# Attention and MoE block on one core: the setup ahead of the first span reordered, with loads on two queues, waits on single constants, and factor maps made transposed by one small product

## The diff under test

Loads: SyncE now issues fk1_w, fk2_w, x of span 0, wk, wq, wv, wo. ScalarE issues fq1_w, fq2_w, the five vectors, the router's bias and weight at its start, and the shared expert's weights only after span 0's input is turned. Factor weights, wq/wk and the rest have a semaphore each.

Waits: VectorE and TensorE wait for the link of the GpSimd chain that they need (ident 2, hblock 5, eps 6, hsrc 7) instead of for the end of the chain. In that chain ones128 is gone, eps_col and hsrc come after hblock, and the 16 increments come behind them.

Factor maps: VectorE spreads the factors over 8 heads on 16 partitions (`spread_f`), TensorE multiplies each with a 16x16 identity, which gives the transposed factor rows on 128 partitions, and one VectorE product with hblock makes `fmap`. The four transposes and the copy behind them are gone.

Order: the four products into `wqk` come as 2, 3, 0, 1, each signalled by itself; two are copied out by VectorE and two by ScalarE, between the steps of the input's norm. The transposes of wv, wo and hsrc, the product for the bias vectors and the clearing of the state (`turn_constants`) come after the transposes of span 0's input. ScalarE loads the root's table at its start (`root_table`).

The diff, cut to its core:

```diff
+IDENT_LINK, HBLOCK_LINK, EPS_LINK, HSRC_LINK = 2, 5, 6, 7
 
 ROUTE_LINKS = 19
-SETUP_LINKS = 21
+SETUP_LINKS = 16
...
-        gsb = sq[0][:].rearrange("p f (h c) -> p (f h) c", c=P)
+        spread_f = sq[0][0:DK].rearrange("p f (h c) -> p (f h) c", c=P)
         fmap = sq[1][:].rearrange("p f (h c) -> p (f h) c", c=P)
         oT = t2("oT", [P, 2, SPAN])
+        rep16 = oT[0][0:DK, 0, 0:P]
...
         @block.sync
         def _(sp):
-            for n, w in enumerate((g["wq"], g["wk"], g["wv"], g["wo"])):
-                sp.dma_start(nat[:, n, :, :], w.rearrange("(r p) d -> p r d", p=P)).then_inc(attn_loaded, 16)
-            for n, w in enumerate((g["fq1_w"], g["fq2_w"], g["fk1_w"], g["fk2_w"])):
-                sp.dma_start(f4[:, n * DK:(n + 1) * DK], w).then_inc(attn_loaded, 16)
-            for n, v in enumerate((g["fq1_b"], g["fq2_b"], g["fk1_b"], g["fk2_b"], g["norm_w"])):
-                sp.dma_start(f4[:, 64 + n:65 + n], v.unsqueeze(1)).then_inc(attn_loaded, 16)
-            sp.dma_start(R["cbias"][:], g["corr_bias"].partition_broadcast(P)).then_inc(attn_loaded, 16)
-            sp.dma_start(wr[:], g["w_router"].rearrange("(k p) e -> p k e", p=P)).then_inc(attn_loaded, 16)
+            def load_weight(n, loaded):
+                w = (g["wq"], g["wk"], g["wv"], g["wo"])[n]
+                sp.dma_start(nat[:, n, :, :], w.rearrange("(r p) d -> p r d", p=P)).then_inc(loaded, 16)
+
+            for n, w in ((2, g["fk1_w"]), (3, g["fk2_w"])):
+                sp.dma_start(f4[:, n * DK:(n + 1) * DK], w).then_inc(factors_loaded, 16)
+            for b in range(B):
+                sp.dma_start(xt[b][:], span(x_rows, b, 0)).then_inc(x_loaded[b], 16)
+            load_weight(1, qk_loaded)
+            load_weight(0, qk_loaded)
+            load_weight(2, attn_loaded)
+            load_weight(3, attn_loaded)
...
-            next_input(0)
...
-            for free in (*xt_turned, *x2_made, *x2nT_stored, *x2_stored, *dispatched, *x2nT_made, score_made,
-                         rank_read, *oT_made):
-                pool.sem_inc(free, FREE)
...
-            link(pool.memset(ones128[:], 1.0))
             link(pool.memset(hblock[:], 1.0))
             keep(hblock[:], [[-DK, 8], [0, DK]], 0, 1)
             keep(hblock[:], [[DK, 8], [0, DK]], DK - 1, -1)
 
+            link(pool.memset(eps_col[:], EPS))
+            link(pool.memset(hsrc[:], 0.0))
+            for free in (*xt_turned, *x2_made, *x2nT_stored, *x2_stored, *dispatched, *x2nT_made, score_made,
+                         rank_read, *oT_made):
+                pool.sem_inc(free, FREE)
...
-            act.wait_ge(attn_loaded, 16 * 15)
...
-            act.wait_ge(consts_made, 1)
-            act.wait_ge(setup_dve, 1)
+            for n, w in ((0, g["fq1_w"]), (1, g["fq2_w"])):
+                act.dma_start(f4[:, n * DK:(n + 1) * DK], w).then_inc(factors_loaded, 16)
+            for n, v in enumerate((g["fq1_b"], g["fq2_b"], g["fk1_b"], g["fk2_b"], g["norm_w"])):
+                act.dma_start(f4[:, 64 + n:65 + n], v.unsqueeze(1)).then_inc(attn_loaded, 16)
+            act.dma_start(R["cbias"][:], g["corr_bias"].partition_broadcast(P)).then_inc(attn_loaded, 16)
+            act.dma_start(wr[:], g["w_router"].rearrange("(k p) e -> p k e", p=P)).then_inc(attn_loaded, 16)
+
+            def load_shared():
...
+            def take_map(m, step):
+                act.wait_ge(setup_pe, step)
+                nc.scalar.activation(wqk[:, m, :, :].rearrange("p k d -> p (k d)"), pg[:, m, :], ACT.Copy)\
+                  .then_inc(setup_act, 1)
...
+            act.wait_ge(const_step, EPS_LINK)
+            root_table()
             input_std(0)
+            take_map(3, 3)
             input_normal(0)
+            take_map(1, 5)
             input_turned(0)
+            load_shared()
+            act.wait_ge(setup_dve, 5)
+            act.wait_ge(consts_made, 1)
...
-            dve.wait_ge(consts_made, 1)
-            link(nc.vector.tensor_copy(rep16[:], bc(ident[0:DK, 0:DK], 1, 8)))
-            link(nc.vector.tensor_scalar(kvmask[:], hblock[:].rearrange("p h d -> p (h d)"), SCALE, None, ALU.mult))
...
+            dve.wait_ge(const_step, IDENT_LINK)
+            link(nc.vector.tensor_copy(rep16.rearrange("p (h d) -> p h d", d=DK), bc(ident[0:DK, 0:DK], 1, 8)))
+            dve.wait_ge(factors_loaded, 64)
+            link(nc.vector.tensor_copy(spread_f.rearrange("p m (h d) -> p m h d", d=DK),
+                                       bc(f4[:, 0:4 * DK].rearrange("p (m d) -> p m d", d=DK), 2, 8)))
+            nc.vector.memset(kT[0][:, 0, 2:3], 0.0).then_inc(setup_dve, 1)
+            dve.wait_ge(const_step, HBLOCK_LINK)
+            dve.wait_ge(setup_pe, 1)
+            link(nc.vector.tensor_tensor(fmap.rearrange("p m (h d) -> p m h d", d=DK),
+                                         bc(pr[:, 0:4 * DK].rearrange("p (m d) -> p m d", d=DK), 2, 8),
+                                         bc(hblock[:], 1, 4), ALU.mult))
+            nc.vector.memset(kT[0][:, 0, 0:1], 0.0).then_inc(setup_dve, 1)
+            dve.wait_ge(const_step, HSRC_LINK)
...
-            nc.vector.memset(kT[0][:, 0, 0:1], 0.0).then_inc(setup_dve, 1)
-            dve.wait_ge(setup_pe, 1)
-            link(nc.vector.tensor_copy(rep[:], pg[:, 0, 0:69]))
-            for m in range(4):
-                link(nc.vector.tensor_tensor(gsb[:, m, :].rearrange("p (h d) -> p h d", d=DK),
-                                             bc(rep[:, m * DK:(m + 1) * DK], 1, 8), hblock[:], ALU.mult))
-            nc.vector.memset(kT[0][:, 0, 1:2], 0.0).then_inc(setup_dve, 1)
-            dve.wait_ge(setup_pe, 2)
-            link(nc.vector.tensor_copy(fmap.rearrange("p m c -> p (m c)"), pg[:, 1, :]))
-            link(nc.vector.tensor_copy(wvT[:].rearrange("p k d -> p (k d)"), pg[:, 2, :]))
-            link(nc.vector.tensor_scalar(woT[:].rearrange("p k d -> p (k d)"), pg[:, 3, :], rep[:, 68:69], None,
-                                         ALU.mult))
-            link(nc.vector.tensor_copy(hexp[:].rearrange("p f c -> p (f c)"), po[0:B * HEADROWS, 0, 0:2 * P]))
-            nc.vector.memset(kT[0][:, 0, 2:3], 0.0).then_inc(setup_dve, 1)
...
+            def take_map(m, step):
+                dve.wait_ge(setup_pe, step)
+                link(nc.vector.tensor_copy(wqk[:, m, :, :].rearrange("p k d -> p (k d)"), pg[:, m, :]))
+                nc.vector.memset(kT[0][:, 0, 1:2], 0.0).then_inc(setup_dve, 1)
+
             input_stats(0)
+            take_map(2, 2)
             input_scale(0)
-            dve.wait_ge(setup_pe, 3)
-            for m in range(4):
-                link(nc.vector.tensor_copy(wqk[:, m, :, :].rearrange("p k d -> p (k d)"), pg[:, m, :]))
+            link(nc.vector.tensor_scalar(kvmask[:], hblock[:].rearrange("p h d -> p (h d)"), SCALE, None, ALU.mult))
+            take_map(0, 4)
+            dve.wait_ge(consts_made, 1)
+            link(nc.vector.tensor_copy(first_row[:], first_i[:]))
+            link(nc.vector.tensor_copy(next_row[:], first_i[:]))
+            link(nc.vector.tensor_copy(g["part_f"][:], g["part_i"][:]))
+            dve.wait_ge(setup_pe, 6)
+            link(nc.vector.tensor_copy(rep[:, 64:69], po[:, 1, 0:5]))
+            link(nc.vector.tensor_copy(wvT[:].rearrange("p k d -> p (k d)"), po[:, 0, :]))
+            link(nc.vector.tensor_copy(hexp[:].rearrange("p f c -> p (f c)"), po[0:B * HEADROWS, 1, P:3 * P]))
+            dve.wait_ge(setup_pe, 7)
+            link(nc.vector.tensor_scalar(woT[:].rearrange("p k d -> p (k d)"), pr[:], rep[:, 68:69], None, ALU.mult))
             nc.vector.memset(kT[0][:, 0, 3:4], 0.0).then_inc(setup_dve, 1)
...
             pe.wait_ge(setup_dve, 1)
-            pe.wait_ge(attn_loaded, 16 * 15)
-            nc.tensor.matmul(pg[:, 0, 0:69], rep16[:].rearrange("p h d -> p (h d)"), f4[:], start=True, stop=True)\
-              .then_inc(setup_pe, 1)
-            for n, bk in ((2, 2), (3, 3)):
-                for k in range(KD):
-                    for r in range(KD):
-                        ins = nc.tensor.transpose(pg[:, bk, (k * KD + r) * P:(k * KD + r + 1) * P],
-                                                  nat[:, n, r, k * P:(k + 1) * P], ident[:])
-            for f in range(2):
-                nc.tensor.transpose(po[0:B * HEADROWS, 0, f * P:(f + 1) * P], hsrc[:, f, :], ident[:])
+            for m in range(4):
+                ins = nc.tensor.matmul(pr[:, m * DK:(m + 1) * DK], spread_f[:, m, :], ident[0:DK, 0:DK],
+                                       start=True, stop=True)
+            ins.then_inc(setup_pe, 1)
+            pe.wait_ge(qk_loaded, 32)
             pe.wait_ge(setup_dve, 2)
-            for m in range(4):
-                ins = nc.tensor.transpose(pg[:, 1, m * P:(m + 1) * P], gsb[:, m, :], ident[:])
-            ins.then_inc(setup_pe, 1)
-            pe.wait_ge(setup_dve, 3)
-            for m in range(4):
+            for m in (2, 3, 0, 1):
                 for k in range(KD):
                     for f in range(2):
```

(51 more changed lines are left out.)

10 lines of the change are left out of this document (1 added, 9 removed).

## What the kernel has to compute

```python
def proj(w):
    return (x @ w.T).reshape(B, L, H, dk).transpose(0, 2, 1, 3)
q, k, v = (proj(wq), proj(wk), proj(wv))
q = (q @ fq1_w.T + fq1_b) * (q @ fq2_w.T + fq2_b)
k = (k @ fk1_w.T + fk1_b) * (k @ fk2_w.T + fk2_b)
# causal linear attention in chunks of 64, per head -> o
o = o * jax.lax.rsqrt(jnp.mean(o * o, axis=-1, keepdims=True) + EPS) * norm_w
return o.transpose(0, 2, 1, 3).reshape(B, L, D) @ wo.T
# x = x + attention(layernorm(x)); x = x + moe(layernorm(x))
# moe: sigmoid router with bias, 4 of 8 groups, 6 of 32 experts, silu(g) * u, plus a shared expert
```

## Baseline

| what | us |
|---|---|
| median of 3 runs | 1147.65 |
| the profiled execution's own time | 1147.26 |
| span of that execution, first to last instruction | 1145.2 |
| first projection of span 0 (TensorE, L897) starts | 29.09 |
| TensorE busy with matmuls | 1061.7 (93%) |
| VectorE, ScalarE, GpSimd busy | 574.0, 375.8, 542.8 |

### Profiler output for the unedited kernel

How to read it: one execution, slowest core, us unless ns; L and a number is a source line. 1 busy time by engine, 2 the same in 40 slices (tenths; PEclk the granted TensorE clock), 3 DMA queues, 4 the chain that set the end, 5 groups by cost and what they waited for, 6 DMA issues and landing times.

```text
span 1145.2 us, 23758 instructions
## 1 busy us (share of the span) xinstructions
PE 1061.7 (93%) x6256; PEld 778.2 (68%) x6257; DVE 574.0 (50%) x1750; ACT 375.8 (33%) x1015; POOL 542.8 (47%) x449
## 2 busy tenths in 40 slices
PE   3999999999999647979999999999999999999998
PEld 3776776777777314547777777777777777777755
DVE  3447676676566524324444444444444444444445
ACT  1444535535444200113333333333333333333310
POOL 2000536437347175204655656566565656665620
PEclk9999999999999777999999999999999999999999
DMA  5213547447347277325666666666666666666678
GB/s 182 89 56 107 167 120 220 132 130 222 123 132 234 74 223 215 120 69 88 102 101 102 103 100 107 102 101 101 101 102 102 101 104 101 104 102 101 93 194 287
DMA packets 140182, 146.41 MB, mean 128 GB/s; under 512 B 13462, under 2 KB 131958, under 8 KB 140150
## 3 DMA queue, kind: packets, MB, share of 16 engines
q0 software_dynamic: 41472, 54.65, 28.8%
q1 hardware_dynamic: 92096, 84.49, 26.3%
q10 hardware_dynamic: 6582, 6.85, 2.3%
HBM read 69.93 MB, written 76.01 MB: 127 GB/s over the span
## 4 chain that ended last, share of the span: by engine, by line
PE 54%; issue 1%; ACT 0%; DVE 0%
PE pb L1631 23%; PE pb L1641 18%; PE pb L1619 4%; PE pb L1651 4%; PE pb L1670 3%; PE pb L1685 2%; ACT xeT L1498 0%; DVE wgu L1591 0%; ACT sg L1511 0%
## 5 line engine op out<-in xcount | busy, mean ns | idle before, releaser
L1484 POOL DMA_INDIRECT acc_d<-ye,token x224 | 349.2, 1559 | 282.2 <-DMA acc_d<-ye,token 119.1
L1631 PE MATMUL pb<-wgu,xeT 128*128 x896 | 304.8, 461 | 2.2 <-ACT xeT L1498 2.2
L253 POOL DMA_INDIRECT rows_d<-xp,slots x192 | 186.3, 970 | 246.8 <-issue 167.4
L1641 PE MATMUL pb<-wd,hT 88*128 x896 | 234.5, 384 | 9.4 <-issue 9.4
L1631 PEld LDWEIGHTS pb<-wgu,xeT 128*128 128x128 f32 x896 | 170.6, 191 | 63.4 <-issue 3.6
L1511 ACT ACTIVATE sg<-pb 128x177 f32<-128x177 f32 x224 | 71.5, 319 | 383.8 <-PE pb L1631 383.8
L1641 PEld LDWEIGHTS pb<-wd,hT 88*128 88x128 f32 x896 | 152.1, 190 | 30.1 <-issue 16.6
L1548 DVE COPY token<-xp 128x1 uint32<-128x1 uint32 x224 | 34.4, 154 | 263.3 <-ACT sg L1511 255.3
L897 PE MATMUL pg<-xnT,wqk 128*128 128x256 f32 x512 | 118.1, 382 | 0.3 <-ACT xnT L536 0.3
L1537 DVE COPY ye<-pb 128x256 f32<-128x256 f32 x224 | 95.0, 424 | 42.8 <-PE pb L1641 25.1
L897 PEld LDWEIGHTS pg<-xnT,wqk 128*128 128x128 f32 x512 | 94.9, 190 | 17.4 <-issue 5.2
(11 more groups left out here) (201 smaller groups left out, 1054.2 us busy)
## 6 DMA issues: line engine op xcount, KB each, us to landing
xp<-rows_d SPq DMA_DIRECT2D x224, 128.5 KB, 2.4
wgu<-acc_d SPq DMA_DIRECT2D x16, 512.0 KB, 8.1
wgu<-in_L_ffn_gate_w SPq DMA_DIRECT2D x16, 352.0 KB
wgu<-in_L_ffn_up_w SPq DMA_DIRECT2D x16, 352.0 KB
wd<-in_L_ffn_down_w ACTq DMA_DIRECT2D x2, 2816.0 KB
rows_d<-pad_row SPq DMA_DIRECT2D x8, 514.0 KB, 11.5
xt<-in_L_attn_x SPq DMA_DIRECT2D x16, 256.0 KB, 3.1
xr<-in_L_attn_x SPq DMA_DIRECT2D x16, 256.0 KB, 3.9
```

Source lines behind the costliest of these rows:

```text
L253: pool.indirect_dma_start(R["rows_d"][:, :], bass.IndirectOffsetOnAxis(ap=R["slots"][:, b * ST + t, k:k + 1], axis=0), R["xp"][p][b][:, t, ...
L1484: pool.indirect_dma_start(acc_d[s % 2][:, :], bass.IndirectOffsetOnAxis(ap=token[s][:], axis=0), ye[z][:], None, compute_op=ALU.add).then_ ...
L1631: ins = nc.tensor.matmul(pb[:, 2 + p, 0:WIDE], xeT[p][:, k, :], wgu[:, bass.ds(e, 1), k, :].rearrange("p o c -> p (o c)"), start=(k == 0), ...
L1641: ins = nc.tensor.matmul(pb[:, 6 + p, 0:D], hT[p][:, k, :], wd[0:MH, bass.ds(e, 1), k, :].rearrange("p o d -> p (o d)"), start=(k == 0), s ...
```

## A guess before measuring

TensorE, busy 93% of 1145.2 us, was taken as the bound, its start delayed by a serial head. Starting the first projection 11.5 earlier gives 1147.26 - 11.5 = 1135.8; 0.4 under the median, so forecast 1136.1, range 1133 to 1142.

## Timing with the edit

New time over old: 0.9897, so faster.

The changed kernel takes 1135.39 us, the median of 6 runs (1132.99 to 1136.3); the kernel before, in 6 runs, 1146.88 (1144.34 to 1149.48). The ratio is 0.9897 with a 95% interval of 0.9879 to 0.9915: 11.5 us faster. The profiled execution has a span of 1133.7 us against 1145.2.

What follows compares the result with a forecast made beforehand.

Steps and rivals of the forecast that it cites:

- Where the time is: Head before the first projection: its start moves from 29.09 to 17.6, 11.5 us earlier, and the shift arrives at the end.
- One sign I had named: After the head: both barriers and the last row come earlier by the same amount as the first projection.
- Landing of wq: Loads in the head: wq issued at 3.2, landing 3.6 later at 6.8, range 6.1 to 7.8.
- Factor maps: Head, beside the weight loads: factors at 3.9, spread 4.7, small products 5.9, masked maps ready at 6.8, upper end 8.5.
- TensorE's two rates: Map products in the head: 3.7 us at the high rate, 7.4 at the low; slow at first, 6.9 to 12.5.
- The dip: Before the first projection: a granted-clock dip of about 3 us costing 1.5, moving its start from 16.5 towards 18.0.
- The input's norm: VectorE and ScalarE beside the map products: statistics done 9.5, map 2 copied 10.2, input normalised by 13.3.
- `turn_constants`: TensorE just ahead of the first projection: transposes, bias product and state clearing take 2.6 us, 5 at the low rate.
- The statistics of span 1's input: Span 0: x for span 1 lands by about 27, needed at 33.0, six us of cover.
- Rival 1: Shared expert's loads on ScalarE stall, ending at 23.6, 4.2 behind the first projection; gain 7.3, time 1140.3, chance 0.09.
- Rivals 2 and 3: 2: gain absorbed in span 0 or at a barrier, 1147.6, chance 0.07; 3: TensorE's low rate outlasts the head, 1161, 0.04.

Runs made afterwards that it cites:

- e1: The changed kernel with VectorE, TensorE and ScalarE again waiting for the end of GpSimd's constant chain instead of single links; 1139.74 us, ratio 0.9926.
- e10: The changed kernel itself, unedited, run again on the same chip beside a variant; 1135.79 us, ratio 0.9899.
- e4: The changed kernel with the router's bias and weight loads moved from ScalarE's start to just before the shared expert's loads; 1134.22 us, ratio 0.9883.
- e9: The changed kernel with four extra 128 KB loads that nothing reads, issued by ScalarE before the shared expert's loads; 1133.27 us, ratio 0.9881.
- e6: The changed kernel with wk and wq issued ahead of x of span 0; 1133.2 us, ratio 0.9862.
- e3: The changed kernel with the factor maps made the old way (rep16 product, masks, four transposes, copy) at the new places and waits; 1134.28 us, ratio 0.9872.
- e5: The changed kernel with 17 unused transposes on TensorE while it waits, 8 before the factor products and 9 before the map products; 1134.94 us, ratio 0.9878.
- e8: The changed kernel with weights before x, 10 idle transposes, early state clearing, and ScalarE's late loads behind span 0's first factors; 1134.39 us, ratio 0.9879.

## Afterwards

### Why the prediction was right, and which of its steps missed

- **Where the time is.** Forecast 1136.1, measured 1135.39; the first projection forecast at 17.6, found at 17.23. The head was the place and its shift arrived: shown by the change itself, 11.9 us in the head and 11.5 in the median, and by e1, where 6.2 us put back into the head gave a median 4.35 higher. One sign I had named did not stand: the barriers were to move by as much as the first projection, and moved by 13.6 and 14.8 in this execution and by 11.0 and 11.4 in e10's.
- **Landing of wq: missed.** The term was 3.2 + 3.6 = 6.8; it was asked for at 3.2 as forecast and landed 5.1 later, at 8.3, beyond my upper end of 7.8. I took the landing of the fourth large load of the earlier trace rows for it without adding what changed around it. The router's small rows are not the cause (e4). The same code landed it 4.8 and 4.3 after its issue in e10 and e9, and the products started at 8.02 and 7.50. Issued before x it landed 3.0 after its issue (e6), so the two x loads ahead of it make 1.3 to 2.1 us. The old head's fourth load also had three ahead and took 3.6; why the new one takes 0.7 to 1.5 more with the same bytes ahead is open.
- **Factor maps: the sum right, the terms not.** Factors 3.17 for 3.9, spread copy 0.41 for about 0.75, four small products 1.85 for 1.2, mask 0.69 for 0.75: ready at 6.6 for 6.8. What I had not foreseen is that with the late wq this branch has 1.7 us of room, so that the maps made transposed bring nothing in this order (e3).
- **TensorE's two rates: right in size, the cause open.** The products took 5.19 against my 5.6, and transposes ran at both rates as in the earlier trace rows. My working for the high rate was off: 5.47 with 3 us at the low rate solves to 4.0 in all at the high one, not to 3.7. The value was right all the same, since in the changed kernel the fast records start 0.11 us apart, 3.6 for 32. The slow start was there: 4 or 5 records in half a microsecond up to 11.2 us and 7 after. The Trainium skill's page "TensorE: Matmul & The Clock Gate" (Part 1) says that an idle array runs at 1.2 GHz and needs sustained work for 2.4. The slow start agrees with it; e5, with TensorE busy from 1.58 on, for the most part with transposes, and slow until 10.7, does not bear it out. The column of the granted clock reads 1.00 through the whole head in every run of the changed kernel and its variants. The first record of the clock in the changed kernel's trace stands at 11.17, where the rate changes, so the 1.00 ahead of it is no reading.
- **The dip: missed.** I added about 1.1 us because the old head had 3 us at granted 0.50. The new head has none: once the fast rate is reached at 11.2, records stay fast to the projections, and the column is 1.00. This and the late wq have opposite signs and cancelled. Without the dip my sum was 16.5; the products started 1.4 later and were 0.4 shorter, the turn and `turn_constants` 0.3 shorter, which gives 17.2. That my 17.6 lies so near the 17.23 is luck.
- **The input's norm:** from the copy of map 2 on each step came up to 1 us later than forecast, normalised by 14.3 for 13.3, since VectorE and ScalarE first copy a map each and so follow wq.
- **`turn_constants`:** 2.6 forecast; from 14.73, where its first weights load, to 17.23 it is 2.5.
- **The statistics of span 1's input:** x was there in time; VectorE went on without a wait at 32.59, 12.0 earlier than in the earlier trace rows.
- **Rival 1, ScalarE's issues: did not come, and wrongly priced.** The four issues ran from 15.05 to 18.05, 3.0 us for my 2.6, and the first bias at 19.25 was released by TensorE. I let a stall past the first projection go through one for one. e4 had VectorE's first factor 3.3 us late and lost 0.4 between the first projection and the scores. Batch 0's four projections write four PSUM banks, so TensorE has work until it needs `kT`, and the two other engines catch up meanwhile (e4's first two bias instructions are 0.84 together, without a gap). At that size of stall the rival's 1140.3 does not follow.
- **Rivals 2 and 3:** no sign of either. The gain arrived, and the first batch's projections took 7.07 us against 7.17 before, so they ran at the high rate.

For how the gain divides, the undone parts in the head of the profiled executions: single constants 6.2, loads 3.1, maps 0.3. They overlap, so they need not add up to 11.9; the order of TensorE's and ScalarE's work was not undone by itself, and that share was not measured.

### What to carry to other kernels

A chain of constants or loads at the start that everybody awaits as a whole is worth cutting into its links: the wait for one semaphore at its end cost 6.2 us of the head here, and about 4 in the median time, for constants of which the first was needed at 1.5. After a head is compressed, ask which branch lands last (here a load); work saved on another branch is saved for nothing. A landing time is only good for the traffic it was read in, and in equal code it moved between 4.3 and 5.1 us here.

### What was unexpected of the hardware

The start of TensorE's work is slow although the column of the granted clock reads 1.00, and filling the idle time before it with transposes did not matter: 5.19 us for the 32 records with a gap of 2.6 before them, 5.16 with 0.3 after some 6 us of work. One combination, e8, had them in 4.36, and which part of it did that is open. In the same kernel the places of the lower granted clock later on move from one execution to the next and change stage C by up to 5.8 us of 639, which is more than most of the single edits here are worth. The first projection's start in a trace tells heads apart to about 0.5 us; the medians of four to six runs scatter by about 2 us.
